# Score stacks stored in the two halves of the partitions, and one mask selection for four heads

**Profiler page.** How to read it: one execution, slowest core, us unless ns; L and a number is a source line. 1 busy time by engine, 2 the same in 40 slices (tenths; PEclk the granted TensorE clock), 3 DMA queues, 4 the chain that set the end, 5 groups by cost and what they waited for, 6 DMA issues and landing times. The chain is left out here.

```text
span 3132.0 us, 72713 instructions
## 1 busy us (share of the span) xinstructions
PE 2671.9 (85%) x18610; PEld 1543.8 (49%) x18825; DVE 2009.3 (64%) x6710; ACT 1635.2 (52%) x3060; POOL 1317.0 (42%) x4105
## 2 busy tenths in 40 slices
PE   2788888888888888887787887877799999999998
PEld 0333333333333333333333333333688888888887
DVE  4777777776777776676676676764555555555554
ACT  1576666666666666665565565565233223332332
POOL 2566666666666666655454554554010010100100
PEclk9999999999999999999898998999899999999999
DMA  4445544444445455334334334341200000000000
GB/s 104 87 94 103 112 96 94 95 94 97 109 101 101 99 100 89 64 73 87 67 75 90 60 86 77 66 91 22 77 21 11 14 17 10 13 17 10 20 10 7
DMA packets 236603, 208.50 MB, mean 67 GB/s; under 512 B 14041, under 2 KB 223145, under 8 KB 236201
## 3 DMA queue, kind: packets, MB, share of 16 engines
q1 hardware_dynamic: 236201, 204.30, 31.9%
HBM read 107.89 MB, written 92.27 MB: 64 GB/s over the span
## 5 line engine op out<-in xcount | busy, mean ns | idle before, releaser
L601 ACT ACTIVATE probs<-score_b 128x640 f32<-128x640 f32 (+4 forms) x2048 | 1119.3, 568 | 733.4 <-PE score_b L451 338.9
L730 DVE CUSTOM_DVE_ANT_0 junk<-score_a,decay 128x512 bf16<-128x512 f32 x1024 | 684.5, 686 | 328.4 <-PE score_a L433 259.7
L433 PE MATMUL score_a<-near 128*128 128x512 bf16 (+2 forms) x1426 | 495.7, 348 | 259.6 <-DMA near<-zeros 177.6
L474 PE MATMUL heads_sum<-probs,values 128*9 128x256 f32 (+3 forms) x6144 | 533.7, 452 | 0.8 <-POOL probs L860 0.4
L1159 ACT ACTIVATE gated<-gate_ps 128x512 f32<-128x512 f32 x384 | 228.2, 598 | 556.9 <-PE gate_ps L1086 454.1
L433 PEld LDWEIGHTS score_a<-near 128*128 128x128 bf16 x1552 | 151.4, 98 | 713.9 <-DVE maxima L730 329.5
L854 POOL TENSOR_SCALAR_AFFINE_SELECT probs<-probs 128x128 f32<-128x128 f32 x1024 | 316.6, 309 | 350.2 <-ACT probs L601 337.6
L860 POOL TENSOR_SCALAR_AFFINE_SELECT probs<-probs 128x128 f32<-128x128 f32 x1024 | 293.3, 301 | 294.9 <-ACT probs L601 285.5
L1097 PEld LDWEIGHTS down_ps<-w_down,hidden 128*128 128x128 f32 x3072 | 360.2, 192 | 9.7
L1097 PE MATMUL down_ps<-w_down,hidden 128*128 128x128 f32 x3072 | 360.9, 275 | 0.0
L455 PE MATMUL score_b<-near 128*128 128x384 bf16 (+3 forms) x1000 | 313.4, 315 | 52.6 <-ACT probs L601 33.5
(11 more groups left out here) (165 smaller groups left out, 3065.4 us busy)
## 6 DMA issues: line engine op xcount, KB each, us to landing
near<-split_terms SPq DMA_DIRECT2D x64, 768.0 KB
split_terms<-parts SPq DMA_DIRECT2D x96, 384.0 KB, 2.6
split_terms<-parts SPq DMA_DIRECT2D x96, 256.0 KB, 3.1
far<-split_terms SPq DMA_DIRECT2D x128, 192.0 KB, 4.1
split_terms<-parts SPq DMA_DIRECT2D x96, 128.0 KB, 3.4
x_in<-in_x SPq DMA_DIRECT2D x32, 256.0 KB, 4.4
near<-max_t SPq DMA_DIRECT2D x384, 4.0 KB
kept_x<-y SPq DMA_DIRECT2D x16, 256.0 KB, 7.9
```

What stands on the lines that cost most here:

```text
L433: nc.tensor.matmul(ps[:, 0:keys], stacked(par, Q_UP)[:, h, P * qt:P * (qt + 1)], stacked(par, K_DOWN)[:, h, 0:keys], start=True, stop=True ...
L474: last = nc.tensor.matmul(heads_sum[32 * j:32 * j + HD + 1, first:end], values[par][:, kt, HEADS_PER_GROUP * g + j, :], probs[:, slot, at: ...
L601: nc.scalar.activation(probs[:, u, 0:wide], score_b[u % 2][:, first:first + wide], ACT.Exp).then_inc(b_exped, 1)
L730: nc.vector.tensor_tensor_reduce(out=junk[:, u % 4, 0:keys], in0=ps[:, 0:keys], in1=table, scale=1.0, scalar=NEG, op0=op, op1=ALU.max, acc ...
```

**Old kernel.**

| what | us |
|---|---|
| median of 3 runs | 3137.59 (3137.37 to 3138.15) |
| the profiled execution | 3134.22 |
| its span in the trace | 3132.0 |
| PE busy | 2671.9 (85%) |
| DVE busy | 2009.3 (64%) |
| ACT busy | 1635.2 (52%) |
| POOL busy | 1317.0 (42%) |

**Task.**

```python
def attention_1(x):                       # "decayed"
    k = ((x @ Wk + x @ Wv) @ W_down) @ W_up_k       # v alike with W_up_v, q = x @ Wq
    s = clip(einsum('bhqd,bhkd->bhqk', q, k) / sqrt(128))
    s = s * exp(-1e-4 * abs(i - j))                 # all 512 x 512 scores
    return softmax(s) @ v
def attention_2(x):                       # "causal", q and k turned by rope
    s = einsum('bhqd,bhkd->bhqk', q, k) * 8 ** -0.5
    s = where(j > i, -inf, s)                       # upper triangle masked
    return softmax(s) @ v
x = x + layernorm(attention_1(layernorm(x)) @ Wo)
u = layernorm(x)
h = u + attention_2(rmsnorm(u)) @ wo
x = x + layernorm(h + moe(rmsnorm(h)))
```

**Patch.** The heads of even number now have their stacks in partitions 0 to 50, those of odd number in partitions 64 to 114 (48 rows of terms, 3 of the maximum), so the tiles are half as long, nothing needs zeroing and each matmul names 48 or 51 rows in place of 128. The maxima's matmuls use the 48 rows alone; the zeros that a transfer put into the maximum rows each batch go. Each stack load becomes two, one per half; the maximum rows come in two transfers of six rows in place of three of four. The units of the maxima now go query block by query block (four heads each, odd head first) in place of head by head. One selection masks the diagonal of four heads, where each head had its own, and the sum of values waits once for it.

```diff
+ROWS = TERM_ROWS + 3
+HALF = P // 2
+PAIRS = HEADS // 2
...
-NEAR_LOADS = 3
-FAR_LOADS = 2
-MAX_LOADS = {DECAYED: 6, CAUSAL: 3}
+NEAR_LOADS = 4
+FAR_LOADS = 4
+MAX_LOADS = {DECAYED: 4, CAUSAL: 2}
...
+def max_tile(u):
+
+    return u // HEADS_PER_GROUP, u % HEADS_PER_GROUP ^ 1
...
-        near = [sb(f"near{i}", [P, 2, HEADS, SEQ], BF16) for i in range(2)]
-        far = sb("far", [P, 2, HEADS, SEQ], BF16)
+        near = [sb(f"near{i}", [P, 2, PAIRS, SEQ], BF16) for i in range(2)]
+        far = sb("far", [P, 2, PAIRS, SEQ], BF16)
...
+        def stacked(par, k, odd, n):
+
+            first = HALF * odd
+            return near[par][first:first + n, k, :, :] if k < 2 else far[first:first + n, k - 2, :, :]
+
+        def head_rows(par, k, h, n):
+
+            return stacked(par, k, h % 2, n)[:, h // 2, :]
...
-            wait_apart(sp, sp_passed, pool_setup, 2)
-            wait_apart(sp, sp_passed, dve_setup, 2)
-            for keys in (stacked(0, K_DOWN), stacked(1, K_DOWN), stacked(0, K_UP)):
-                sp.dma_start(keys[MAX_ROW:MAX_ROW + 3, :, :],
-                             ones3[:, :].unsqueeze(1).to_broadcast([3, HEADS, SEQ])).then_inc(ones_loaded, 16)
-            wait_apart(sp, sp_passed, ones_loaded, 48)
+            wait_apart(sp, sp_passed, dve_setup, 1)
+            for odd in range(2):
+                for rows in (max_rows(0, K_DOWN, odd), max_rows(1, K_DOWN, odd), max_rows(0, K_UP, odd)):
+                    sp.dma_start(rows, ones3[:, :].unsqueeze(1).to_broadcast([3, PAIRS, SEQ]))\
+                      .then_inc(ones_loaded, 16)
+            wait_apart(sp, sp_passed, ones_loaded, 96)
...
-            def load_stack(par, k, h0, h1, signal):
-                src = t["scratch"][par, k, h0:h1].rearrange("h d n s -> (d n) h s")
-                sp.dma_start(stacked(par, k)[0:TERM_ROWS, h0:h1, :], src).then_inc(signal, 16)
+            def load_stack(par, k, p0, p1, signal):
+                src = t["scratch"][par, k].rearrange("(c e) d n s -> e (d n) c s", e=2)
+                for odd in range(2):
+                    sp.dma_start(stacked(par, k, odd, TERM_ROWS)[:, p0:p1, :], src[odd, :, p0:p1, :])\
+                      .then_inc(signal, 16)
...
-                load_stack(par, Q_UP, 0, HEADS, near_loaded)
-                load_stack(par, K_DOWN, 0, HEADS, near_loaded)
-
-                sp.dma_start(stacked(par, Q_UP)[MAX_ROW:MAX_ROW + 3, :, :],
-                             zeros3[:, :].unsqueeze(1).to_broadcast([3, HEADS, SEQ])).then_inc(near_loaded, 16)
+                load_stack(par, Q_UP, 0, PAIRS, near_loaded)
+                load_stack(par, K_DOWN, 0, PAIRS, near_loaded)
...
             def score_for_max(b, par, kind, kp, g, u):
-                j, qt = divmod(u, QT)
+                qt, j = max_tile(u)
...
-                nc.tensor.matmul(ps[:, 0:keys], stacked(par, Q_UP)[:, h, P * qt:P * (qt + 1)],
-                                 stacked(par, K_DOWN)[:, h, 0:keys], start=True, stop=True).then_inc(a_scored, 1)
+                nc.tensor.matmul(ps[:, 0:keys], head_rows(par, Q_UP, h, TERM_ROWS)[:, P * qt:P * (qt + 1)],
+                                 head_rows(par, K_DOWN, h, TERM_ROWS)[:, 0:keys], start=True, stop=True)\
+                  .then_inc(a_scored, 1)
...
-                    nc.tensor.matmul(ps[:, SEQ - cut:SEQ], stacked(par, K_DOWN)[:, h, keys],
-                                     stacked(par, Q_UP)[:, h, 0:cut], start=True, stop=True)
+                    nc.tensor.matmul(ps[:, SEQ - cut:SEQ], head_rows(par, K_DOWN, h, ROWS)[:, keys],
+                                     head_rows(par, Q_UP, h, ROWS)[:, 0:cut], start=True, stop=True)
...
             def sum_values(grp, kt):
...
+                pe.wait_ge(b_masked, 16 * b + QT * g + kt + 1)
...
-                        if m == 0:
-                            pe.wait_ge(b_masked, 64 * b + UNITS * g + slot + 1)
...
-            nc.vector.memset(near[0][:, :, :, :].rearrange("p a h n -> p (a h n)").bitcast(F32), 0.0)
-            link(2, nc.vector.memset(far[:, :, 0:HEADS // 2, :].rearrange("p a h n -> p a (h n)").bitcast(F32), 0.0))
+            link(2, nc.vector.memset(heads_sum[:, :], 0.0))
...
-            def mask(grp, u):
+            wait_apart(pool, pool_passed, pool_setup, 1)
+
+            def mask(grp, kt):
                 b, g, _, kind = grp
-                kt, j = divmod(u, HEADS_PER_GROUP)
-                wait_apart(pool, pool_passed, b_exped, 64 * b + UNITS * g + u + 1)
-                tile = probs[:, u, :]
+                wait_apart(pool, pool_passed, b_exped, 64 * b + UNITS * g + HEADS_PER_GROUP * (kt + 1))
+                tiles = probs[:, HEADS_PER_GROUP * kt:HEADS_PER_GROUP * (kt + 1), :]
                 if kind == DECAYED:
-                    low, high = tile[:, P * kt:P * (kt + 1)], tile[:, P * (kt + 1):P * (kt + 2)]
+                    low, high = tiles[:, :, P * kt:P * (kt + 1)], tiles[:, :, P * (kt + 1):P * (kt + 2)]
                     nc.gpsimd.affine_select(out=low, in_=low, compare_op=ALU.is_ge, fill=0.0, base=0,
-                                            pattern=[[-1, P]], channel_multiplier=1)
+                                            pattern=[[0, HEADS_PER_GROUP], [-1, P]], channel_multiplier=1)
                     nc.gpsimd.affine_select(out=high, in_=high, compare_op=ALU.is_ge, fill=0.0, base=-1,
-                                            pattern=[[1, P]], channel_multiplier=-1).then_inc(b_masked, 1)
+                                            pattern=[[0, HEADS_PER_GROUP], [1, P]], channel_multiplier=-1)\
+                      .then_inc(b_masked, 1)
                 else:
-                    diag = tile[:, 0:P]
+                    diag = tiles[:, :, 0:P]
                     nc.gpsimd.affine_select(out=diag, in_=diag, compare_op=ALU.is_ge, fill=0.0, base=0,
-                                            pattern=[[1, P]], channel_multiplier=-1).then_inc(b_masked, 1)
+                                            pattern=[[0, HEADS_PER_GROUP], [1, P]], channel_multiplier=-1)\
+                      .then_inc(b_masked, 1)
```

More of the change, by code:

```diff
@@ L166, in attention_program @@
         ones3 = sb("ones3", [3, SEQ], BF16)
-        zeros3 = sb("zeros3", [3, SEQ], BF16)
         minus_half = sb("minus_half", [P, 2 * QT])
@@ L186, in attention_program @@
         y_small = sb("y_small", [P, QT])
-        maxima = sb("maxima", [P, GROUPS, QT, HEADS_PER_GROUP])
-        minus_max = sb("minus_max", [P, 2, QT, HEADS_PER_GROUP])
-        max_parts = sb("max_parts", [P, QT, 3, HEADS_PER_GROUP], BF16)
+        maxima = sb("maxima", [P, GROUPS, QT, 2, 2])
+        minus_max = sb("minus_max", [P, 2, QT, 2, 2])
+        max_parts = sb("max_parts", [P, QT, 2, 3, 2], BF16)
         max_t = [sb(f"max_t{i}", [3 * HEADS_PER_GROUP, SEQ], BF16) for i in range(2)]
@@ L200, in attention_program, with max_rows @@
         squares = sb("squares", [P, 2])
-        def stacked(par, k):
-            return near[par][:, k, :, :] if k < 2 else far[:, k - 2, :, :]
+        def stacked(par, k, odd, n):
[3 more added lines that the diff above has]
+            return stacked(par, k, h % 2, n)[:, h // 2, :]
+        def max_rows(par, k, odd):
+            first = HALF * odd + MAX_ROW
+            return near[par][first:first + 3, k, :, :] if k < 2 else far[first:first + 3, k - 2, :, :]
         score_a = [pb(f"score_a{i}", [P, SEQ]) for i in range(2)]
@@ L306, in load_max_rows @@
                 wait_apart(sp, sp_passed, maxt_taken, s + 1)
-                h = HEADS_PER_GROUP * g
                 for q in (Q_UP, Q_DOWN)[:1 if kind == CAUSAL else 2]:
[L309 to L312, removed]
+                    for odd in range(2):
+                        sp.dma_start(max_rows(par, q, odd)[:, 2 * g:2 * g + 2, :],
+                                     max_t[g % 2][6 * odd:6 * (odd + 1), :]).then_inc(max_rows_loaded, 16)
             def store_parts(p, kind, par, i):
@@ L340, in load_far @@
                 wait_apart(sp, sp_passed, far_loaded, 16 * FAR_LOADS * (GROUPS * b + g))
-                h = HEADS_PER_GROUP * g
-                load_stack(par, Q_DOWN, h, h + HEADS_PER_GROUP, far_loaded)
-                load_stack(par, K_UP, h, h + HEADS_PER_GROUP, far_loaded)
+                load_stack(par, Q_DOWN, 2 * g, 2 * g + 2, far_loaded)
+                load_stack(par, K_UP, 2 * g, 2 * g + 2, far_loaded)
             def body(b, par, ka, kp, kn):
@@ L417, in _ @@
             pe.wait_ge(dve_setup, 8)
-            pe.wait_ge(ones_loaded, 48)
+            pe.wait_ge(ones_loaded, 96)
             if decayed:
@@ L447, in score_minus_max @@
                 if kind == DECAYED:
-                    nc.tensor.matmul(ps[:, SEQ - cut:SEQ], stacked(par, K_DOWN)[:, h, keys],
-                                     stacked(par, Q_UP)[:, h, 0:cut], start=True, stop=True)
-                    nc.tensor.matmul(ps[:, SEQ:2 * SEQ - P * kt], stacked(par, K_UP)[:, h, keys],
```

(25 more changed lines are left out.)

**Effect.** The kernel now needs 2.8% less time.

The changed kernel takes 3048.14 us (median of 4 runs, 3037.35 to 3064.74), the kernel before 3137.87 us: a ratio of 0.9717, 95% interval 0.9666 to 0.9768. The profiled execution after took 3037.35 us, with a span of 3035.6 us.

What follows compares the result with a forecast made beforehand. It saw TensorE handing score banks in order to VectorE and ScalarE, neither full, with TensorE waiting for near tiles and VectorE soon limiting. 3138 - 8 - 45 - 65 + 15 gave about 3035 us, 8 times in 10 within 2920 to 3125.

Steps and rivals of the forecast that it cites:

- The start: At the kernel's start, removing the memsets that hold the load of ones back until 14.5 us saves some 8 us.
- The zeros' transfer: At batch starts, dropping the last-ending transfer of zeros takes 2 us off each of 26 later waits; 45 us counted.
- The overlap: In attention, maxima and softmax score matmuls in different row halves overlap, saving 65 us, a sixth of VectorE's score_a wait.
- The order: In the causal stage, maxima by query block come short first and long last, no longer mixed; costs 15 us.
- The mask: GpSimd's mask work falls, but it hardly ever releases the value sums (0.4 us), so no gain was counted.
- The way to a slower kernel: Row halves do not overlap; long causal units and the mask's longer step cost more than saved: about 3177 us, slower 0.09.

**Why the prediction was right, and where its terms were off.**

The forecast of 3035 us, 2920 to 3125, held the measured 3048 us, and the direction was right. The main cause of the net gain is the lighter loading around a batch's start, for which TensorE waits less, and not the row halves: with all of the change but the halves the kernel took 3076.3 us, which is 64 of the 90 us gained, and TensorE's wait for the near tiles was 109.3 us in place of 177.6. The row halves bring the other 28 us as the balance of a larger gain and a loss. In the profiled executions they take 71.6 us off 14 decayed batches, where the score matmuls overlap, and give 33.8 us back in 15 causal batches, where TensorE's clock is lower. (These two executions were the slowest of its four without the halves and the fastest of its four with them, so they set the kernels 46 us apart, where the medians differ by 28.)

- **The start, forecast at 8 us, measured 8.0, in part by luck.** The first score matmul starts at 56.5 us and not at 64.5. The forecast gave all of it to the memsets that are gone. They explain 3.6 us, by which the near loads go out earlier (between two kernels with all stacks in one half, without and with the memsets, the first score matmul moved by 3.7 us). The other 4.4 us are a shorter time from the loads' issue to the matmul, which the forecast did not count here.
- **The zeros' transfer, forecast at 45 us.** The mechanism was right, the size was not. With the zeros moved ahead of the last stores and nothing else changed, the time from issue to the first matmul of a waiting causal batch fell from 15.7 to 13.8 us, near the 2 us forecast, but the wait fell by only 31 us and the kernel took only 18 us less (3121.4 against 3139.4). The forecast left out the rest: with all of the change but the halves the wait is 109 us and the kernel takes 64 us less than before, despite an order of the units that costs 19 us when tried alone. Of the same 15.7 us, the rest of the change short of the halves takes off another 0.7, and the halves 1.4 more. Which of the cut loads, the fewer transfers of maximum rows and the shared mask saves the time beyond the zeros was not tried apart. Beside the zeros and the order it comes to some 65 us, and the wait fell by only 37 us more, so part of it stays unexplained.
- **The overlap, forecast at 65 us.** The two score matmuls do start together (612.73 us both, where they were 0.23 us apart). Against the kernel with all of the change but the halves, TensorE's matmuls take 787 us and not 922 in 14 decayed batches, and a batch fell from 73.3 to 68.2 us. A shorter wait explains 1.1 us of that, so some 4 us a batch, about 56 us in the 14, are left for the overlap and what else the halves bring. As forecast, VectorE then holds TensorE back: TensorE's waits for the maxima there rose from 32.8 to 132.7 us. The step's failure is in the net size, since causal batches rose from 53.6 to 55.9 us.
- **What the forecast missed: the clock.** In a window of the causal stage the granted clock is 0.93 with 128 rows named in every score matmul and all stacks in one half, 0.83 with 128 in the softmax matmuls and 48 in those for the maxima, and 0.66 with 48 and 51; after the change, with 48 and 51 rows in two overlapping halves, it is 0.82. The order of the units is the same in all four. The other executions of these kernels agree: over the whole run the clock was 0.959 to 0.963, 0.930 to 0.936, 0.841 to 0.860, and 0.921 to 0.931. So the clock goes with the rows that the matmuls name and with whether they lie in one half or in two; why it does stays open. With all stacks in one half and 48 and 51 rows named, the kernel took 3348.2 us. By the batches after the change at 0.88 and 0.71 (55.7 us on average, and 64.2), 0.11 less clock costs 5 to 6 us a causal batch, an estimate, since a slow batch and a low clock also cause one another.
- **The order, forecast at +15 us,** measured +19 (3160.1 against 3141.1) on the kernel before. With a mixed causal order in the changed kernel the median fell by 15 us, to 3032.9, within overlapping intervals and at a clock of 0.81 in place of 0.82.
- **The mask, forecast at nothing,** is worth nothing in the changed kernel: with the selections for each head again it took 3044.5 us, while GpSimd worked 358 us more.
- **The way to a slower kernel,** row halves that do not overlap, was put at 3177 us. A kernel without the overlap took 3348: its clock fell too, and that forecast had no term for the clock.

That the sum came out so near is luck. The zeros and the order were put at 30 us less together, and all of the change but the halves and the start took 64 us off; the overlap and the start were put at 73 us less, and brought 28. The two misses, 34 and 45 us, nearly cancel.

**What to carry to other kernels.**

Where an engine waits for a transfer at the start of each stage, look at the whole chain from its issue to the first use: here, what went before the matmuls (a small transfer issued last, and the transfers around it) was worth more in the end than the overlap of the matmuls. Do not take the sum of such waits as the gain, though: it was shortest, 39 us, in the slowest kernel, and of the 119 us by which it fell with the change, 68 fell in the stage that became slower. Before cutting a matmul from 128 named rows to the rows that hold data, compare the granted clock of the stage: with halves that overlap it paid here, with rows merely left out this kernel became 6% slower. And when parts are tried alone, put one run beside them that has all but the suspected cause; here that run showed that 64 of the 90 us needed no overlap.

**What was not expected of the hardware.**

- Rows of zeros had a use: with all stacks in one half, at the same number of columns and in the same order, the causal clock was 0.66 with 48 and 51 named rows and 0.93 with 128.
- The lower level of the clock can last while TensorE works: over 30 us at about 0.5 with TensorE busy 3.3 to 5.0 us of each 5.
- A switch between a matmul of 48 rows and one of 128 rows, both from partition 0, cost about 0.1 us each way (0.32 us from start to start in place of 0.22 to 0.23).
- Three 48 KB transfers into three partitions each, the first issued at 14.5 us, held TensorE until 22.8 us before the change: 8.3 us, about as long as a 384 KB load of stacks takes to land (7.7 us after).
